# Input loads on one queue, unread products started from a cleared tile, and eight unread products among the last groups

## What was changed

The loads that ScalarE issued are issued by SyncE, among those of x: x 0, graph, x 1, W1, x 2, vectors, x 3 to 7, rows, the other matrices, x 8 to 15. The waits between loads of x are as before, written out in place of the loop. VectorE sets 256 columns of the tile `gates` to one at the start, and the first unread products, nine in place of five, read it and wait for nothing else. In the closing order of TensorE stand eight pieces `unread`, each one product of 256 columns on the loaded W1 into PSUM bank 4, which `conv1` used and no longer needs. No other piece is moved.

```diff
--- before.py
+++ after.py
@@ -17,7 +17,7 @@
 GATE_I, GATE_F, GATE_G, GATE_O = range(4)
 EPS = 1e-5
 MASKED = 1e30
-SPIN_FIRST, SPIN_BN2, SPIN_L1 = 5, 5, 4
+SPIN_FIRST, SPIN_BN2, SPIN_L1 = 9, 5, 4
 FIRST_LATE = 12
 OUT_BANKS = (6, 7, 0, 1, 2, 3)
 AHEAD_OUT = 5
@@ -180,8 +180,9 @@
 l2_turn.14 values.11 conv2.13 scores.11 l3_turn.12 neigh1.14 turn_probs.10 conv1.14 attend.9 l2_turn.15
 back.16 values.12 attend.10 turn_probs.11 neigh2.14 scores.12 l3_turn.13 neigh1.15 conv2.14 values.13 conv1.15
 l2_turn.16 scores.13 neigh1.16 neigh2.15 conv1.16 conv2.15 attend.11 neigh2.16 l3_turn.14 turn_probs.12
-conv2.16 values.14 attend.12 l3_turn.15 scores.14 turn_probs.13 values.15 attend.13 l3_turn.16 scores.15
-values.16 turn_probs.14 scores.16 attend.14 turn_probs.15 attend.15 turn_probs.16 attend.16
+conv2.16 values.14 attend.12 l3_turn.15 scores.14 turn_probs.13 values.15 unread.0 attend.13 l3_turn.16
+scores.15 unread.1 values.16 unread.2 unread.3 turn_probs.14 scores.16 unread.4 attend.14 turn_probs.15
+unread.5 unread.6 attend.15 turn_probs.16 unread.7 attend.16
 """)
 CLOSING_ACT = pieces_of("""
 exponent.8 neigh1.11 l3_ht.9 l2_norm.12 conv1.11 l3_norm.10 l2_ht.12 l3_ht.10 neigh1.12 neigh2.11 probs_t.8
@@ -370,12 +371,24 @@
         @block.sync
         def _(sp):
 
-            for q in range(XQ):
-                sp.dma_start(group(X, q), group(x_d, q)).then_inc(x_in[q], 16)
-            with sp.Fori(1, NG // XQ) as turn:
-                for q in range(XQ):
-                    sp.wait_ge(x_in[q], turn * 16)
-                    sp.dma_start(group(X, turn * XQ + q), group(x_d, turn * XQ + q)).then_inc(x_in[q], 16)
+            def load(g):
+                q = g % XQ
+                past(sp, x_in[q], (g // XQ) * 16)
+                sp.dma_start(group(X, g), group(x_d, g)).then_inc(x_in[q], 16)
+
+            load(0)
+            sp.dma_start(graph[:], graph_d).then_inc(graph_in, 16)
+            load(1)
+            sp.dma_start(mats[:, M_W1A:M_W2A, :], mats_d[:, M_W1A:M_W2A, :]).then_inc(w1_in, 16)
+            load(2)
+            sp.dma_start(vecs[:], vecs_d).then_inc(vecs_in, 16)
+            load(3)
+            for g in range(4, 8):
+                load(g)
+            sp.dma_start(rows[:], rows_d.unsqueeze(0).broadcast_to([P, N_ROWS, P])).then_inc(rows_in, 16)
+            sp.dma_start(mats[:, M_W2A:N_MATS, :], mats_d[:, M_W2A:N_MATS, :]).then_inc(mats_in, 16)
+            for g in range(8, NG):
+                load(g)
             sp.wait_ge(s("l0c_z"), L1_HALF)
             sp.dma_start(raw_w[:], lstm_d).then_inc(lstm_in, 16)
 
@@ -584,12 +597,7 @@
 
         @block.scalar
         def _(act):
-            act.dma_start(graph[:], graph_d).then_inc(graph_in, 16)
-            act.dma_start(mats[:, M_W1A:M_W2A, :], mats_d[:, M_W1A:M_W2A, :]).then_inc(w1_in, 16)
             act.preload_act_table_set("sigmoid_and_others")
-            act.dma_start(vecs[:], vecs_d).then_inc(vecs_in, 16)
-            act.dma_start(rows[:], rows_d.unsqueeze(0).broadcast_to([P, N_ROWS, P])).then_inc(rows_in, 16)
-            act.dma_start(mats[:, M_W2A:N_MATS, :], mats_d[:, M_W2A:N_MATS, :]).then_inc(mats_in, 16)
 
             def evacuate(g, par, bank, dst, ready, used, done, uses=1):
 
@@ -750,6 +758,8 @@
 
         @block.vector
         def _(dve):
+
+            nc.vector.memset(gates[:, 0, 0, 0:GC // 2], 1.0).then_inc(s("cleared"), 1)
 
             def degrees():
 
@@ -1027,8 +1037,9 @@
                 for _ in range(times):
                     mm(PS[:, bank, 0:data.shape[1]], data[:, 0:P], data, start=True, stop=True)
 
-            pe.wait_ge(x_in[0], 16)
-            spin(7, SPIN_FIRST, X[:, 0:GC // 2])
+            cleared = gates[:, 0, 0, 0:GC // 2]
+            pe.wait_ge(s("cleared"), 1)
+            spin(7, SPIN_FIRST, cleared)
             pe.wait_ge(s("dinv_diag"), 1)
             mm(PS[:, 0, 0:P], An[:], Dinv[:], start=True, stop=True).then_inc(s("ahat_mm"), 1)
             pe.wait_ge(s("ahat_ready"), 1)
@@ -1040,7 +1051,7 @@
                 past(pe, s("l0_e"), g - 1)
                 per_token_tile(par, st[:, 1, par, :], AhatT[:]).then_inc(s("l0_agg"), 1)
                 if g == 0:
-                    spin(7, 1, X[:, 0:GC // 2])
+                    spin(7, 1, cleared)
 
             def l0_hidden(m, name):
 
@@ -1214,7 +1225,11 @@
                               wh[:, g % WH_SLOTS, i, 0:P], start=i == 0, stop=i == LATE_TILES[g] - 1, skip_group_check=True)
                 last.then_inc(s("l3_att"), 1)
 
-            stages = {"back": l1_back, "l2_turn": l2_turn, "neigh1": l2_n1, "conv1": l2_c1, "neigh2": l2_n2,
+            def unread(g, par):
+
+                spin(BANK["conv1"], 1, mats[:, M_W1A:M_W1B + 1, :].rearrange("p k c -> p (k c)"))
+
+            stages = {"unread": unread, "back": l1_back, "l2_turn": l2_turn, "neigh1": l2_n1, "conv1": l2_c1, "neigh2": l2_n2,
                       "conv2": l2_c2, "l3_turn": l3_turn, "values": l3_values, "scores": l3_scores,
                       "turn_probs": l3_turn_probs, "attend": l3_attend}
             pe.wait_ge(s("l1_lo"), L1_HALF)
```

## What the kernel has to compute

```python
h = relu(layernorm(x)); x = x + gcn_batchnorm(h, adj)       # A_hat h W1, batch norm, relu, W2, batch norm
h = relu(layernorm(x)); x = x + gcn_lstm(h, adj)            # 2 graph layers, LSTMs over windows of 1, 2, 3, 4 nodes
h = relu(layernorm(x)); x = x + graph_conv_twice(h, adj)    # (h + conv(conv(h))) / 2
h = relu(layernorm(x)); x = x + attention(h, h @ W, a)      # leaky scores, softmax over all nodes of a graph, times Wh

# A_hat of the first layer, from the loaded graph
A_norm = A + I
deg = sum(A_norm, 0) + sum(A_norm, 1) - diag(A_norm)
A_hat = A_norm * rsqrt(deg)[:, None] * rsqrt(deg)[None, :]
```

## Baseline

| | |
|---|---|
| median of 3 runs | 570.25 us (570.02 to 571.42) |
| the profiled execution's own time | 572.29 us |
| its span | 570.5 us |
| TensorE busy | 549.5 us, 96% |
| VectorE busy | 462.0 us, 81% |
| ScalarE busy | 442.6 us, 78% |
| mean granted clock of TensorE | 0.991 |
| load of one group of x, 256 KB, issue to landing (median of 16) | 4.0 us |
| store of one group, 256 KB, issue to landing (median of 15) | 2.0 us |
| load of the graph, 192 KB | 4.2 us |
| load of the matrices W1, 128 KB | 4.7 us |
| load of the other matrices, 640 KB | 9.2 us |

### Profiler output for the unedited kernel

The page is one execution under the profiler, slowest core; times in us unless marked ns, Lnnn a source line. Parts: engine busy times, 40 slices in busy tenths (PEclk is TensorE's granted clock), DMA queues, the critical chain, the costliest instruction groups (busy, mean ns, idle before and its releaser), DMA issues.

```text
span 570.5 us, 9638 instructions
## 1 busy us (share of the span) xinstructions
PE 549.5 (96%) x2927; PEld 432.0 (76%) x2927; DVE 462.0 (81%) x1322; ACT 442.6 (78%) x918; POOL 162.2 (28%) x268
## 2 busy tenths in 40 slices
PE   5998999999999999999999999999989999999995
PEld 4654344888886788888888888887667878787884
DVE  6998687899768999898888777896577878778785
ACT  4998895999878878788768656576669787888883
POOL 3442403233730000000000002042456565664530
PEclk9999999999999999999999999999999999999996
DMA  7400000120000000000000000000000000000101
GB/s 239 141 2 1 1 1 1 30 120 2 2 1 0 1 1 2 0 1 1 2 0 1 1 1 2 0 1 1 1 0 21 20 28 30 18 20 20 57 26 68
DMA packets 5666, 12.30 MB, mean 22 GB/s; under 512 B 752, under 2 KB 1392, under 8 KB 5488
## 3 DMA queue, kind: packets, MB, share of 16 engines
q1 hardware_dynamic: 4896, 10.49, 5.2%
q10 hardware_dynamic: 720, 1.20, 0.6%
HBM read 7.49 MB, written 4.19 MB: 20 GB/s over the span
## 4 chain that ended last, share of the span: by engine, by line
PE 51%; DVE 8%; ACT 3%; issue 2%; POOL 1%; DVEq 0%; ACTq 0%; POOLq 0%
PE PS L1248 18%; PE PS L1257 12%; PE PS L1014 6%; PE PS L1021 4%; PE PS L1213 3%; PE PS L1189 2%; PE PS L1172 2%; PE PS L1157 2%; PE PS L1155 2%; DVE gates L992 1%; DVE ig L974 1%; DVE tstats L459 1%; PE PS L1199 1%; DVE cell L976 1%; POOL norm L485 1%
## 5 line engine op out<-in xcount | busy, mean ns | idle before, releaser
L727 ACT ACTIVATE gates<-PS,gate_bias 128x512 f32<-128x512 f32 (+1 forms) x230 | 145.6, 673 | 31.8 <-PE PS L1257 24.0
L1248 PE MATMUL PS<-h_hi,w 128*128 128x512 f32 (+1 forms) x460 | 145.4, 385 | 0.5 <-ACT gates L727 0.4
L1248 PEld LDWEIGHTS PS<-h_hi,w 128*128 128x128 f32 x460 | 86.4, 188 | 17.7 <-issue 1.2
L1248 PE MATMUL PS<-h_lo,w 128*128 128x512 f32 (+1 forms) x230 | 88.1, 383 | 0.0
L1257 PE MATMUL PS<-s_hi,w 128*128 128x512 f32 (+1 forms) x256 | 82.4, 383 | 1.0 <-DVE s_lo L996 0.8
L568 POOL TENSOR_TENSOR early<-h_hi,h_lo 128x512 f32<-128x512 f32 (+1 forms) x17 | 21.4, 1266 | 198.9 <-DVE h_lo L996 195.4
L459 DVE BATCH_NORM_STATS2 tstats<-X 128x6 f32<-128x128 f32 x256 | 55.8, 280 | 5.7 <-DMA X<-in_x 4.8
L992 DVE TENSOR_TENSOR gates<-gates 128x512 f32<-128x512 f32 (+1 forms) x66 | 44.2, 669 | 14.2 <-ACT gates L742 13.7
L1257 PEld LDWEIGHTS PS<-s_hi,w 128*128 128x128 f32 x256 | 48.1, 188 | 9.9 <-DVE s_lo L996 2.4
L441 ACT ACTIVATE st<-X,norm 128x128 f32<-128x128 f32 x114 | 48.1, 507 | 6.7 <-POOL norm L505 6.6
L742 ACT ACTIVATE gates<-cell 128x512 f32<-128x512 f32 (+1 forms) x50 | 30.6, 611 | 27.9 <-DVE cell L979 27.9
(11 more groups left out here) (134 smaller groups left out, 1148.6 us busy)
## 6 DMA issues: line engine op xcount, KB each, us to landing
X<-in_x SPq DMA_DIRECT2D x16, 256.0 KB, 4.0
out<-X SPq DMA_DIRECT2D x15, 256.0 KB, 2.0
raw_w<-in_lstm SPq DMA_DIRECT2D x1, 2048.0 KB, 7.6
mats<-in_mats ACTq DMA_DIRECT2D x1, 640.0 KB, 9.2
out<-X SPq DMA_DIRECT2D x2, 128.0 KB, 1.7
graph<-in_graph ACTq DMA_DIRECT2D x1, 192.0 KB, 4.2
rows<-in_rows ACTq DMA_DIRECT2D x1, 192.0 KB, 8.2
mats<-in_mats ACTq DMA_DIRECT2D x1, 128.0 KB, 4.7
```

The source lines that it names most:

```text
L727: nc.scalar.activation(gates[:, n % 2, gate, 0:width(p)], bank(gate, n, p), func, bias=gate_bias[:, col:col + 1]).then_inc(s(name + "_done ...
L1248: last = mm(bank(gate, n, p), wt[:, p - 1, gate, :], windows((h_hi, h_lo)[part], p, j, half, u), start=k == 0, stop=k == 2 and j == 0)
```

## On the chip

Run time stayed within half a per cent, down by 0.34%.

| | before | changed |
|---|---|---|
| median, 11 runs each | 571.42 us (570.02 to 572.00) | 569.13 us (568.91 to 569.28) |
| ratio, 95% interval | | 0.9966 (0.9956 to 0.9976) |
| the profiled execution's own time | 572.29 us | 568.91 us |
| its span | 570.5 us | 567.1 us |
| mean granted clock in it | 0.991 | 1.000 |

The change is faster by 0.34%, which is 1.9 us of 571.42. (The medians lie 2.3 us apart, as that of before stands in the larger of its two clusters.) The two profiled executions differ by 3.4 us. That difference is the key to the case. The 11 times of before form two clusters, four from 570.02 to 570.25 and seven from 571.31 to 572.00 us, and the profiled execution is slower than all of them. The 11 times of the changed kernel lie within 0.4 us.

A forecast was written before the change was run, and what follows sets the result against it. TensorE was taken to bound both places the change acts, at the end together with a serial chain. Sum: 570.25 - 2.3 (end) + 0.2 (unread products) - 0.7 (head) = 567.45 us; predicted 567.5 us, range 565.9 to 569.6.

The forecast's parts named there:

- a full clock at the end: Closing TensorE chain from 560 us: at full clock instead of mean 0.57, the chain is 2.3 us shorter.
- an earlier first load: Head: first group of x, issued alone, lands about 0.7 us earlier than 4.78 us, shifting statistics, normalisation and TensorE-bound stage.
- at full clock the chain is shorter by 0.9 + 0.6 + 0.6 + 0.2 = 2.3 us: End: four-tile `attend` 1.16 us instead of 2.07, two closing ones 0.6 instead of 1.19 and 1.22; probabilities turn between those two.
- The unread products' own price: End pauses: eight products need 3.5 us; two overrun by 0.2 us each where VectorE is nearly full; 0.2 us charged.
- The early products: Head: the nine starting near 1 us hide nothing in the sum, so no gain was counted.
- the clock is already up when real work begins: Head: reason given for counting no gain from the early products.
- The way to slower that was named: Head: clock drops in 1.7 us pause before graph scaling, opening products cost about 3 us, time 572.8 us; slower 0.06.

## Looking back

### Why the forecast gain was too large, and where the measured gain comes from

The change was forecast to save 2.8 us; it saved 0.34% (0.24 to 0.44%), which is 1.9 us. The forecast added two gains: a full clock at the end, 2.3 us less 0.2 for the added products, and an earlier first load, 0.7 us. Both mechanisms were right. What failed is the step "at full clock the chain is shorter by 0.9 + 0.6 + 0.6 + 0.2 = 2.3 us", in that it was taken off 570.25 us, the time of an execution that had nothing like it to gain. From 570.25 us the loads' 0.9 us alone lead to 569.35; measured were 569.13, not 567.45.

**Main cause of the measured gain.** It has two parts.

- The first group of x lands earlier, worth about 0.9 us. It was ready at 3.36 to 3.47 us in four traces with all loads on one queue, and at 4.23 to 4.76 us in four traces with two queues. With the new loads alone, the executions that kept the full clock took 569.05 to 569.32 us, against 569.75 to 570.40 for before; with everything but the new loads, ten of twelve took 569.79 to 569.98, against 568.91 to 569.28 for the whole change. Medians of like executions, with and without the new loads, lie 0.7 to 1.2 us apart in four such comparisons.
- The unread products keep the clock at 2.4 GHz to the last product, worth about 1.7 us, but only in executions that would have lost it. In 34 executions of before, the 12 with a mean clock of 0.991 to 0.993 took 571.23 to 572.20 us; of the 22 with 0.997 or 0.998, 19 took 569.75 to 570.40, and three took 571.17 to 571.55, for a reason that their clock does not show. In the four kernels that have the unread products, 41 executions, none had less than 0.997; in before, the loads alone and the early products alone, 34 of 75 had 0.995 or less.

No part shows this gain by itself in the time of all its executions: the loads alone gave a ratio of 0.9992, the unread products alone 0.9997, the early products alone 1.0001, and each interval includes 1. Each leaves one of the losses in place: eight of twelve executions with the loads alone lost the clock, and four of twelve with the unread products alone took 571.15 to 571.50 us at a full clock. With both, and five early products, five of six took 568.83 to 569.29 us.

**The end, forecast at 2.3 us less 0.2.** On the trace it came out: from the start of the last four-tile attention product (`attend.14`) on, the changed kernel's span is shorter by 2.05 us. But the trace of before was of an execution in which the clock fell near 560.7 us. Often the clock holds until about 565 us, when the last product ends, and then nothing is to be gained: in two traces with a full clock, one with the unread products and one without, the last three attention products start within 0.01 us of each other (560.65, 563.12 and 564.59 us; 560.64, 563.11 and 564.59), and both spans are 568.0 us. The numbers for this stood in the table ahead of the forecast: that execution took 572.29 us, and the three timed ones 570.02, 570.25 and 571.42. By its cluster 570.25 was an execution without the loss, and the price of the loss was subtracted from it. With seven of eleven executions of before in the slow cluster, the end is worth about 7/11 of 1.7 us, or 1.1 us, and with 0.9 us of the loads 2.0 us, close to the measured 1.9. This is an estimate: the clock of these eleven is not on record, and two of them, 571.31 and 571.42, could be executions that kept the clock, like the three at 571.17 to 571.55. The share also varies: 12 of 34 and 7 of 17 executions of before lost the clock beside the other kernels, which makes the end worth 0.6 to 0.7 us. So the size of the measured gain is in part the luck of which executions of before were timed.

**The unread products' own price, forecast at 0.2 us.** None shows. The two traces at full clock just named differ by 0.01 us, and between the trace of before and that of the change the pieces behind them stand 1.31 to 1.35 us earlier than before, like those ahead of them. Without them and without the new early products but with the new loads, full-clock executions took 569.05 to 569.32 us, and the changed kernel takes 568.91 to 569.28. The pauses absorb all eight.

**The loads, forecast at 0.7 us.** The mechanism held and the size was a little low: 0.9 us between executions that kept the clock and 1.3 us between the two profiled executions, one of which had the latest landing of the four with two queues, 4.76 us. The forecast left open whether the other queue or the next loads of x delayed the first. With x 0 to x 3 issued back to back on the single queue, x 0 was ready at 3.44 us all the same. So the distance to the next loads of x did not matter, and it was the second queue. That agrees with the Trainium skill, page "DMA: Bandwidth & Descriptors", section "Queues, rings and completion order": each DMA engine takes turns between the rings that have work, and SyncE and ScalarE own one ring each on the same engines.

The place of the graph in the queue matters as much. Behind four groups of x it came 2.4 us late for VectorE, and that kernel took 573.42 us, 0.43% more than before. In the execution traced the clock fell in TensorE's pause of 2.9 us; three of nine executions, at a mean clock of 0.998, had no such stretch and were no quicker. The new order, x 0, graph, x 1, avoids this.

**The early products, forecast to matter nothing.** For the median this is what was measured: alone they gave a ratio of 1.0001 (0.9988 to 1.0014), and the whole change with five products on x in place of the nine gave 0.9964 (0.9950 to 0.9977), against 0.9966 for the whole. But the forecast's premise, "the clock is already up when real work begins", is not true of every execution. In one, with five products on x, the first aggregation took 2.08 us where others take 1.16, and the execution 570.56 us where its fellows took 568.83 to 569.29. Of the executions with a mean clock of 0.997 or more, 11 of 54 with five early products took over 570.5 us, and 2 of 28 with nine (the kernel with the late graph left out). These two read 0.997 where the other ten of their kernel read 0.999 or 1.00, while the eleven read what their quick fellows read; so they may be another kind of loss. That points to an insurance, but the numbers are small and only one slow opening has been seen in a trace: what the early products are worth stays open.

**The way to slower that was named** (the clock falls in the pause between the early products and the scaled graph) did not happen in the changed kernel. The products ended at 7.1 us, as assumed, but with x landing earlier the graph's product followed at 7.84 us: the pause is 0.73 us, not 1.7, and all eleven executions had a mean clock of 0.999 or 1.00. (The forecast's 1.7 us was too long by its own terms: 9.12 us for that product before, less 0.7, leaves 1.3 us behind 7.1.) The mechanism itself is real, as the trace of the kernel with the late graph shows, after a pause of 2.90 us. Whether it also made the two executions above 571 us that read 0.997, in the kernel with nine early products and the loads as before, is open; some 3 us at half clock would fit it, and no trace of them exists.

### What to carry to other kernels

Compare the profiled execution's own time with the timed ones before pricing anything from its trace; if it is slower than their median, find what it has that they lack, and weigh a saving by how often the loss occurs. A clock loss near the end of a kernel is such a thing: filling the pauses of the last groups cost nothing here, where the filler fitted them, and it took the executions with the loss away. It did not narrow the spread by itself (1.7 us over 12 executions); the whole change did (2.0 us over 11 executions before, 0.4 us after). At the start, issue the transfer that everything waits for first, with no second queue beside it, and the next one that the chain needs directly behind it.

### What the runs showed of the hardware

- At the start of an execution the granted clock can read 1.00 while TensorE runs slow. The early products of the changed kernel took 5.94 us for nine, 0.66 us each, and those of the kernel before 3.89 us for five, 0.78 us each, where steady work takes about 0.43 us for 256 columns (an estimate from 46 records in 10.00 us). The slow opening above, with 2.08 us for an aggregation that took 1.16 us in other executions, also reads 1.00.
- How long TensorE runs slow at the start differs between executions of nearly the same kernel: the nine products took 5.94, 6.24 and 7.03 us in three traces, and the five on x 3.89, 4.38, 4.63, 3.94 and 4.63 us in five. The Trainium skill says so, page "TensorE: Matmul & The Clock Gate", section "What's actually happening": the activity monitor does not start with the kernel, so the number of slow products changes from run to run. The traces agree.
- The same pauses, of 1.21 and 0.60 us ahead of the last four-tile attention product, lost the clock near 560.7 us in the profiled execution of before, and not before 565 us in one of the kernel that added the early products alone. A pause of 2.90 us after 3.94 us of products lost it at the head.
